# A two-layer graph network and a hypergraph layer on one core: the first two blocks' h by row tiles, and the last pair of chunks by column halves

**Profiler page.** One profiled execution on the slowest core, in us unless ns is written; L12 is line 12 of the kernel. 1 busy time (PEld: TensorE's weight loads), 2 busy tenths in 40 slices (PEclk: granted clock), 3 DMA queues, 4 the chain that ended last, 5 costly groups with the idle time before them and its releaser, 6 DMA issues.

```text
span 1171.3 us, 14935 instructions
## 1 busy us (share of the span) xinstructions
PE 1161.0 (99%) x5365; PEld 968.1 (83%) x5365; DVE 991.5 (85%) x924; ACT 629.7 (54%) x847; POOL 56.5 (5%) x106
## 2 busy tenths in 40 slices
PE   8999999999999999999999999999999999999998
PEld 7888888888888888888888888888888888888886
DVE  8988977878787787888989889787999889888986
ACT  6556655556565643354454544545676666665331
POOL 0000000000000000000000000000000000000000
PEclk9999999999999999999999999999999999999999
DMA  9688988888898869889898999999999999998640
GB/s 328 191 262 314 316 314 322 298 312 295 318 333 303 313 209 313 311 317 318 304 336 301 324 329 308 329 310 354 392 371 373 359 382 366 345 392 300 221 162 36
DMA packets 101017, 359.64 MB, mean 307 GB/s; under 512 B 11152, under 2 KB 11728, under 8 KB 100944
## 3 DMA queue, kind: packets, MB, share of 16 engines
q1 hardware_dynamic: 87744, 312.25, 74.6%
q0 software_dynamic: 12912, 46.18, 11.1%
q10 hardware_dynamic: 288, 0.26, 0.1%
HBM read 303.04 MB, written 55.61 MB: 306 GB/s over the span
## 4 chain that ended last, share of the span: by engine, by line
PE 97%; DVE 1%; DMA 1%; ACT 0%; issue 0%; SPq 0%; DVEq 0%; ACTq 0%
PE main L1241 31%; PE main L1242 30%; PE main L1243 30%; PE made L1241 1%; PE made L1243 1%; PE made L1242 1%; DMA raw<-inc_mem 1%; PE made L1327 1%; PE turned L1264 0%; DVE stats L846 0%; PE turned L1304 0%; DMA x_all<-x_rows 0%; ACT x_all L622 0%; ACT hi_last L759 0%; DVE h_head L838 0%; DVE made L1236 0%
## 5 line engine op out<-in xcount | busy, mean ns | idle before, releaser
L1243 PE MATMUL main<-lo,g_hi 128*128 128x512 f32 x1280 | 498.2, 389 | 0.0
L1241 PE MATMUL main<-hi,g_hi 128*128 128x512 f32 x1200 | 469.5, 391 | 0.0
L1242 PE MATMUL main<-hi,g_lo 128*128 128x512 f32 x1200 | 467.0, 389 | 0.0
L739 ACT ACTIVATE hi<-raw 128x1024 fp32r<-128x1024 f32 x256 | 270.4, 1059 | 276.6 <-PE main L1243 215.7
L838 DVE TENSOR_TENSOR lo<-raw,hi 128x1024 fp32r<-128x1024 f32 x256 | 313.0, 1223 | 122.7 <-PE main L1243 119.2
L1243 PEld LDWEIGHTS main<-lo,g_hi 128*128 128x128 f32 x1280 | 240.3, 188 | 50.4
L1241 PEld LDWEIGHTS main<-hi,g_hi 128*128 128x128 f32 x1200 | 225.3, 188 | 47.5 <-issue 0.6
L1242 PEld LDWEIGHTS main<-hi,g_lo 128*128 128x128 f32 x1200 | 225.4, 188 | 45.2
L916 DVE SCALAR_TENSOR_TENSOR acc<-raw,acc 128x1024 f32<-128x1024 f32 x120 | 146.2, 1218 | 0.7
L1241 PE MATMUL main<-hi_last,g_hi 128*128 128x512 f32 x336 | 131.0, 390 | 0.2 <-ACT hi_last L759 0.2
L1242 PE MATMUL main<-hi_last,g_lo 128*128 128x512 f32 x336 | 130.7, 389 | 0.0
(11 more groups left out here) (158 smaller groups left out, 1118.4 us busy)
## 6 DMA issues: line engine op xcount, KB each, us to landing
raw<-adj_t SPq DMA_DIRECT2D x280, 512.0 KB, 5.9
rows_late<-adj_rows SPq DMA_DIRECT2D x64, 512.0 KB, 8.1
inc_mem<-made SPq DMA_DIRECT2D x46, 512.0 KB, 6.5
nat<-adj_rows SPq DMA_DIRECT2D x32, 512.0 KB, 5.6
xblk<-adj_rows SPq DMA_DIRECT2D x32, 512.0 KB, 5.8
h_old<-h_mem POOLq DMA_DIRECT2D x28, 512.0 KB, 7.2
raw_first<-inc_mem SPq DMA_DIRECT2D x22, 512.0 KB, 6.7
raw_first<-adj_t SPq DMA_DIRECT2D x22, 512.0 KB, 6.1
```

Source lines behind the costliest of these rows:

```text
L739: nc.scalar.activation(hi_at(n), raw_at(n), ACT.Copy).then_inc(hi_ready, 1)
L1241: nc.tensor.matmul(dest, stationary[HI], moving[HI], start=start, stop=False)
L1242: nc.tensor.matmul(dest, stationary[LO], moving[HI], start=False, stop=False)
L1243: return nc.tensor.matmul(dest, stationary[HI], moving[LO], start=False, stop=stop)
```

**Old kernel.**

- median of 3 runs: 1175.41 us (1174.51 to 1176.16)
- the profiled execution's own time: 1173.12 us
- its span: 1171.3 us
- TensorE busy: 1161.0 us (99%)
- VectorE busy: 991.5 us (85%)
- ScalarE busy: 629.7 us (54%)
- GpSimd busy: 56.5 us (5%)
- granted TensorE clock, mean: 0.998

**Reference program.**

```python
h = jnp.maximum(_layernorm(x, axis=-1), 0.0)          # x: 4096 x 256, adj: 4096 x 4096
for W in (W1, W2):                                    # W: 512 x 256
    h = relu(concatenate([h, adj @ h], axis=1) @ W)
x = x + h
h = jnp.maximum(_layernorm(x, axis=-1), 0.0)
head = (adj > 0).astype(f32)
head = head / jnp.maximum(jnp.sqrt(jnp.sum(head * head, axis=-1, keepdims=True)), 1e-12)
inc = adj + head
return x + (inc @ h) / jnp.sum(inc, axis=-1, keepdims=True)
```

**Modification.** In the head, h of blocks 0 and 1 is made by row tiles of 128 instead of halves: four tiles in four banks, each transposed, split and multiplied by itself. VectorE scales (without the relu) some row tiles of blocks 0 to 2 (`SCALED`), and the relu is then taken in the split. The low parts of the four weight pieces are computed by GpSimd. TensorE warms up with 14 matmuls instead of 16 and multiplies with W_a (`head_times_wa`) directly after each of the first two blocks' made products, ahead of the next transposes. VectorE's order in the first three blocks is rewritten: only the first tile's sums of the next block stand ahead of h, and the other sums, `split_chunk` and `count_chunk` behind it. At the end, the last pair's products with k = 1 are taken in two halves of the columns into the banks `turned`; what the earlier pairs summed for k = 1 is scaled and added beforehand. The store of the output block before the last goes out from SyncE's queue instead of GpSimd's. In the diff, which is set four spaces to the left, the semaphores' declarations (`kept_ready`, `scaled`), VectorE's removed `split_w` and the waits that only count anew are left out.

```diff
-WARM = 16
+WARM = 14
...
-HALVED = 2
+BY_TILE = 2
+SCALED = {0: (1, 2, 3), 1: (1, 3), 2: (1, 3)}
+SCALED_ALL = sum(len(tiles) for tiles in SCALED.values())
+LAST_PARTS = ((0, slice(0, BW)), (1, slice(0, BW // 2)), (1, slice(BW // 2, BW)))
...
     def head_h_of(b):
...
-    def half_of(ap, half):
-        return ap[:, :, half * (BW // 2):(half + 1) * (BW // 2)]
-    def half_turned(half):
-        return half_of(main[:, 1, :, :] if half else turned[:, :, :], half)
+    def tile_of(ap, t):
+        return ap[:, :, t * P:(t + 1) * P]
+    def tile_turned(t):
+        bank = (turned[:, 0, :], turned[:, 1, :], main[:, 1, 0, :], main[:, 1, 1, :])[t]
+        return bank[:, 0:K * P].rearrange("p (k n) -> p k n", k=K)
+    def scaled_before(b):
+        return sum(len(tiles) for a, tiles in SCALED.items() if a < b)
+    def normed_before(b):
+        return IT * b - scaled_before(b)
     def tiles(b):
...
                 late += 1
-        for k in range(K):
-            sp.wait_ge(xblk_ready, 2 * NB + k)
-            sp.dma_start(out[NB - 1, :, k * BW:(k + 1) * BW], x_last[:, k, :]).then_inc(last_stored, 16)
-        sp.wait_ge(last_stored, 16 * K)
+        sp.wait_ge(xblk_ready, 2 * NB - 1)
+        sp.dma_start(out[NB - 2, :, :], xblk[:, :, :].rearrange("p k n -> p (k n)")).then_inc(last_stored, 16)
+        for n, (k, columns) in enumerate(LAST_PARTS):
+            sp.wait_ge(xblk_ready, 2 * NB + n)
+            sp.dma_start(out[NB - 1, :, k * BW + columns.start:k * BW + columns.stop], x_last[:, k, columns]
+                         ).then_inc(last_stored, 16)
+        sp.wait_ge(last_stored, 16 * (1 + len(LAST_PARTS)))
     @block.gpsimd
     def _(pool):
...
+        def split_w(n):
+            place = W_ORDER[n][1]
+            pool.wait_ge(w_hi_ready, n + 1)
+            nc.gpsimd.tensor_tensor(w_of[place][LO], w_raw[n], w_of[place][HI].bitcast(f32), ALU.subtract
+                                    ).then_inc(w_lo_ready, 1)
+        split_w(0)
...
             pool.dma_start(w_raw[n], w[W_ORDER[n][0], :, :, :]).then_inc(w_loaded[n], 16)
+        for n in range(1, 4):
+            split_w(n)
         def load_h(q, k):
...
                 pool.dma_start(rd_last, rd_mem[b:b + 1, :].partition_broadcast(P)).then_inc(last_loaded, 16)
-            if b:
+            if 1 <= b < NB - 1:
...
     @block.scalar
...
         def head_norm(b):
...
             for t in range(IT):
+                if t in SCALED.get(b, ()):
+                    continue
...
-        def half_h(b, half):
-            if half == 0:
-                act.wait_ge(first_turned, b + 1)
+        def tile_h(b, t):
+            if t < IT - 1:
+                act.wait_ge(first_turned, (IT - 1) * b + t + 1)
...
                 act.wait_ge(turned_done, b + 1)
-            nc.scalar.activation(half_of(head_h_of(b)[HI], half), half_turned(half), ACT.Copy
-                                 ).then_inc(first_hi if half == 0 else h_hi_ready, 1)
+            nc.scalar.activation(tile_of(head_h_of(b)[HI], t), tile_turned(t), ACT.Relu
+                                 ).then_inc(first_hi if t < IT - 1 else h_hi_ready, 1)
         def head_h(b):
-            if b == 0:
-                return
-            if b < HALVED:
-                for half in range(2):
-                    half_h(b, half)
-                return
...
             nc.scalar.activation(head_part(HI, b).rearrange("p (k n) -> p k n", k=K), turned[:, :, :],
-                                 ACT.Copy).then_inc(h_hi_ready, 1)
+                                 ACT.Relu if b in SCALED else ACT.Copy).then_inc(h_hi_ready, 1)
         def head_g(b):
...
         head_norm(0)
-        half_h(0, 0)
+        for t in range(IT):
+            tile_h(0, t)
+        split_w(1)
         ln_root(2, OTHER)
-        half_h(0, 1)
-        split_w(1)
-        for b in range(NB):
+        head_g(0)
+        head_norm(1)
+        split_chunk(0)
+        for t in range(IT):
+            tile_h(1, t)
+        split_chunk(1)
+        ln_root(3, TWO)
+        head_g(1)
+        head_norm(2)
+        split_w(2)
+        for b in range(2, NB):
...
         def head_sums(b):
...
-        def half_h(b, half):
-            if half == 0:
-                dve.wait_ge(first_hi, b + 1)
+        def scale_x(b):
+            dve.wait_ge(rstd_ready, b // 2 + 2 if b else 1)
+            for t in SCALED[b]:
+                n = b % 2 * IT + t
+                nc.vector.tensor_scalar(x_all[:, b, t, :], x_all[:, b, t, :], rstd[:, n:n + 1], shift[:, n:n + 1],
+                                        ALU.mult, ALU.add).then_inc(scaled, 1)
+        def tile_h(b, t):
+            if t < IT - 1:
+                dve.wait_ge(first_hi, (IT - 1) * b + t + 1)
...
                 dve.wait_ge(h_hi_ready, b + 1)
-            high, low = (half_of(part, half) for part in head_h_of(b))
-            lo_of(low, half_turned(half), high).then_inc(first_lo if half == 0 else h_lo_ready, 1)
+            high, low = (tile_of(part, t) for part in head_h_of(b))
+            lo_of(low, tile_turned(t), high, relu=True).then_inc(first_lo if t < IT - 1 else h_lo_ready, 1)
         def head_h(b):
-            if b == 0:
-                return
-            if b < HALVED:
-                for half in range(2):
-                    half_h(b, half)
-                return
             dve.wait_ge(h_hi_ready, b + 1)
-            lo_of(head_part(LO, b).rearrange("p (k n) -> p k n", k=K), turned[:, :, :],
-                  head_part(HI, b).rearrange("p (k n) -> p k n", k=K)).then_inc(h_lo_ready, 1)
+            high, low = head_h_of(b)
+            lo_of(low, turned[:, :, :], high, relu=b in SCALED).then_inc(h_lo_ready, 1)
         def head_g(b):
...
         ln_rstd(1, ONE)
-        split_w(0)
+        scale_x(0)
         dve.wait_ge(x_loaded[0], 16)
-        ln_stats(head_sums(1), 2, OTHER)
-        half_h(0, 0)
+        ln_sums([x_all[:, 1, 0, :]], IT)
+        for t in range(IT):
+            tile_h(0, t)
+        ln_stats(ln_sums([x_all[:, 1, t, :] for t in range(1, IT)], IT + 1), 2, OTHER)
         ln_rstd(2, OTHER)
-        half_h(0, 1)
-        split_w(1)
-        for b in range(NB):
+        scale_x(1)
+        head_g(0)
+        dve.wait_ge(x_loaded[1], 16)
+        ln_sums([x_all[:, 2, 0, :]])
+        for t in range(IT):
+            tile_h(1, t)
+        ln_sums([x_all[:, 2, t, :] for t in range(1, IT)], 1)
+        ln_stats(head_sums(3), 3, TWO)
+        split_chunk(0)
+        dve.wait_ge(normed, normed_before(2))
+        ln_rstd(3, TWO)
+        scale_x(2)
+        split_chunk(1)
+        count_chunk(0)
+        head_g(1)
+        head_h(2)
+        count_chunk(1)
+        for b in range(2, NB):
...
             stats_now = b % 2 == 0 and b + 2 < NB
-            head_h(b)
+            if b > 2:
+                head_h(b)
...
+        result = nat[:, :, :].rearrange("p t d -> p (t d)").rearrange("p (k n) -> p k n", k=K)
...
         dve.wait_ge(xblk_ready, 2 * NB - 1)
-        for k in range(K):
+        dve.wait_ge(chunk_done, 3 * CHUNKS - 2)
+        nc.vector.tensor_tensor(result[:, 1, :], main[:, 1, 1, :], rd_last, ALU.mult).then_inc(product, 1)
+        dve.wait_ge(product, NB)
+        nc.vector.tensor_tensor(x_last[:, 1, :], result[:, 1, :], x_last[:, 1, :], ALU.add).then_inc(kept_ready, 1)
+        for n, (k, columns) in enumerate(LAST_PARTS):
+            dve.wait_ge(group_done, n + 1)
             if k == 0:
-                dve.wait_ge(group_done, NB)
+                source = main[:, 1, 0, :]
             else:
-                dve.wait_ge(chunk_done, 3 * CHUNKS)
-            result = nat[:, 2 * k:2 * k + 2, :].rearrange("p t d -> p (t d)")
-            nc.vector.tensor_tensor(result, main[:, 1, k, :], rd_last, ALU.mult).then_inc(product, 1)
-            dve.wait_ge(product, NB + k)
-            nc.vector.tensor_tensor(x_last[:, k, :], result, x_last[:, k, :], ALU.add).then_inc(xblk_ready, 1)
+                source = turned[:, n - 1, columns]
+                dve.wait_ge(kept_ready, 1)
+            nc.vector.tensor_tensor(result[:, k, columns], source, rd_last[:, columns], ALU.mult).then_inc(product, 1)
+            dve.wait_ge(product, NB + n + 1)
+            nc.vector.tensor_tensor(x_last[:, k, columns], result[:, k, columns], x_last[:, k, columns], ALU.add
+                                    ).then_inc(xblk_ready, 1)
     @block.tensor
     def _(pe):
...
-        def times_wb(dest, h, halved=0):
+        def times_wb(dest, h, by_tile=0):
             for t in range(IT):
-                if halved and t == 0:
-                    pe.wait_ge(first_lo, halved)
-                if halved and t == IT // 2:
-                    pe.wait_ge(h_lo_ready, halved)
+                if by_tile and t < IT - 1:
+                    pe.wait_ge(first_lo, (IT - 1) * (by_tile - 1) + t + 1)
+                if by_tile and t == IT - 1:
+                    pe.wait_ge(h_lo_ready, by_tile)
...
         def head_turn(b):
...
                 pe.wait_ge(h_lo_ready, b)
```

(75 more changed lines are left out.)

**Outcome.** New time over old: 0.9971, so close to no change.

The changed kernel takes 1170.97 us (median of 8 runs, 1170.67 to 1172.18) against 1174.84 us (8 runs, 1172.88 to 1176.16): a ratio of 0.9971, 95% interval 0.9961 to 0.9982. By the ratio that is 3.4 us less, 2.1 to 4.6 us by its interval. The profiled execution took 1170.68 us, with a span of 1168.9 us; that of the kernel before, 1173.12 us, was one of its faster ones, so the two spans differ by only 2.4 us.

What follows compares the result with a forecast made beforehand. The prediction took TensorE as busy from the third block's transposes to the end, so only head and tail could move: 1175.4 - 1.5 (head) - 0.7 (tail) = 1173.2 us, range 1171.6 to 1175.0.

Steps and rivals of the forecast that it cites:

- the starting value: Time of the kernel before, 1175.4 us, from which the prediction subtracted its head and tail gains.
- The tail's sum: After the last product: halves, more matmuls and a smaller last store together were to gain 0.7 us.
- VectorE's last two operations: After the last product: multiplication and addition of 0.68 and 0.69 us become some 0.36 us each, 0.65 us gained.
- the dearer half-width products: At the end: twenty-four matmuls of half the columns at 0.12 us instead of twelve at 0.23 cost 0.15 us.
- a smaller store: At the end: the last store is half as large, perhaps 0.2 us gained.
- The head's gain: Before TensorE's unbroken stretch of work: an earlier start, less what VectorE hands back, was to gain 1.5 us.
- 2 us gained: In the head: chunk 0's products were to begin about 2 us earlier, net of the third block's late statistics.
- up to 0.5 us handed back: In the head: VectorE, the tight engine with a postponed count before the fourth block's h, returns up to 0.5 us.
- The first made product: In the head: by row tiles it was to start at about 8.6 us instead of 10.18, 1.55 us earlier.
- TensorE's wait ahead of the second block's made products: In the head: this wait was to fall from 2.05 us to about 0.4 us.
- The third block's normalization: In the head: its shift was to come at about 22.2 us, the block's transposes about 1.5 us behind TensorE.
- 1.5 us of slack between them: In the kernel before, VectorE's h of the fourth block was ready 1.5 us before TensorE's use of it.

**Why the prediction missed.**

The prediction was 1173.2 us, with a range of 1171.6 to 1175.0; the kernel takes 1170.97. It had the direction and too small a size, 2.2 us against 3.4 by the ratio, and it had the shares wrong: it put 1.5 us on the head, which brought about nothing, and 0.7 us on the end, which brought 2.4. That the direction came out right is owed for the most part to a term that it didn't have. Of the distance in the time itself, 0.6 us is the starting value (1175.4 us, the median of 3 runs, against 1174.84).

**The main cause: GpSimd ended its program too late, and that set the end of the span.** In every profile in which GpSimd's last wait came late, the span ended 8.3 to 8.4 us behind it, with nothing in between that the timeline shows: 8.3 us in the kernel before (GpSimd's store of the output block before the last landed at 1163.0, span 1171.3), 8.3 us with the head alone changed (1163.1, 1171.4), 8.4 us when GpSimd's store was put back into the changed kernel, 8.4 us when GpSimd only waited for VectorE until 1165.02 and stored nothing. With that store put back, the changed kernel took 1173.53 us, a ratio of 0.9998 to the kernel before: all of the gain gone. With that store alone moved to SyncE in the kernel before, it took 1172.55 us against 1174.89, a ratio of 0.9986 (0.9977 to 0.9995), 1.6 us less. What GpSimd does in these 8.4 us the trace does not show; that they hang on its last wait is shown, their content is not.

**The tail's sum left this term out.** For the end of the kernel the prediction counted VectorE's last two operations (0.65 us), the dearer half-width products (0.15 us against) and a smaller store (0.2 us), in all 0.7 us; the move of GpSimd's store to SyncE, which is part of the change, got no term. The sizes of what it counted were fair: with only the store moved, 4.0 us were left behind the last product, and 3.1 us with the halves and the smaller last store as well, 0.9 us less. But by this sum the kernel before should have ended at about 1169.9: last addition at 1167.33, 2.1 us until the store landed, and 0.5 us to the span's end as in the changed kernel. It ended at 1171.3. These 1.4 us stood open in the profile of before, and the step that failed is that they weren't looked for: the chain of waits ended with VectorE's addition at 1167.33 and was taken for the whole end. Without the store's move the halves bring nothing, as the kernel with GpSimd's store put back shows (1173.53 us against 1173.9). The changed end on the old head brought a ratio of 0.998, 2.35 us, against the forecast 0.7.

**The head's gain was forecast at 1.5 us (2 us gained, up to 0.5 us handed back) and is about nothing.** With the changed head alone the kernel took 1173.45 us against 1173.9, a ratio of 0.9997 (0.9988 to 1.0006), so at most 1.4 us less. In the traces 1.1 us was gained at chunk 0's products, and more than that was handed back. Three terms:

- The first made product was put at 8.6 us and came at 9.58. One reason is that VectorE's three scalings (128x256) and GpSimd's low part of W met. In the changed kernel VectorE's three took 2.01 us from 6.76, one of them 1.36 us and the others 0.41, while GpSimd was at its subtraction from 7.00 for 1.30 us. In the kernel in which GpSimd only waits at the end, GpSimd's subtraction had finished before (6.43 plus 1.26 us), and the same three took 1.11 us:

```profile
...
6.43 1.26 POOL L512 TENSOR_TENSOR w_b<-xblk,w_b 128x512 fp32r<-128x512 f32 x1 [4.86 <-ACT w_b L641]
...
7.82 1.11 DVE L914 TENSOR_SCALAR x_all<-x_all,rstd,shift 128x256 f32<-128x256 f32 x3
...
```

The page "SBUF — State Buffer" of the Trainium skill (Terms) describes a pair of ports that VectorE and GpSimd arbitrate for, held for a whole instruction while the loser "fully blocks"; the 1.36 us beside the 0.41 agrees. From the start of the scalings to the first made product it was 2.82 us in the one (6.76 to 9.58) and 2.18 in the other (7.82 to 10.00), so the meeting accounts for about 0.6 us of the 1.0.

- TensorE's wait ahead of the second block's made products was put at 0.4 us and was 0.37. The third block's normalization was rightly seen to come late: its shift at 22.78 us (forecast 22.2), and TensorE waited 1.18 us for its transposes (forecast about 1.5), which began at 23.72.

- The step that failed in the head is what VectorE hands back behind that: "up to 0.5 us". At the fourth block's transposes the lead over the kernel before was 0.97 us, at the fifth's it was -0.32, so 1.29 us were handed back, in waits for the low part of chunk 3 and for h of the fourth block. The prediction's own figures don't give 0.5: with products that come 2 us earlier, an h of the fourth block that comes 1.2 us later, and 1.5 us of slack between them, 1.7 us are left to wait, unless VectorE itself runs ahead, for which it had no figure. VectorE did not run ahead: that h came 1.55 us later (39.23 instead of 37.68). And chunk 3's low part, which stands in the same order of VectorE ahead of that h, was left out. With 2.2 us of counting taken from VectorE in that stretch, both waits vanished, the fifth block's transposes began at 42.33 us instead of 43.48, 1.15 us earlier, with a span 1.1 us shorter (1167.8 against 1168.9).

**What remains between 2.4 and 3.4 us stays open.** The two profiled spans differ by 2.4 us, the ratio says 3.4 (2.1 to 4.6). The times hint that the new head makes the longer executions rarer: in one series 16 of 33 runs of the kernel before took over 1174 us, 1 of 11 with the head alone changed, and 2 of 11 of the changed kernel with GpSimd's store put back. A fall of TensorE's granted clock is one candidate. With the old head it fell in two of three profiles, once to 0.57 over 20 to 24 us behind a wait of 2.06 us, once to 0.50 over 12 to 14 us behind a wait of 1.01 us; the first cost 1.48 us (4.43 instead of 2.95 us for the same products). In all five profiles with the new head it stayed at 1.00 there. But the profiles are few, and the mean granted clock of single runs can't decide it, because it is lowered behind the last product too. In the profile of the kernel before the mean is 0.998, and yet the clock was at 1.00 in every window up to 1166 us and fell only when TensorE had finished (window, its length, busy time and instructions of TensorE, its weight loads, VectorE, ScalarE and GpSimd, granted clock, share of the transfers, GB/s):

```profile
...
1164.00:1166.00 2.00, 1.80 (x8) 1.15 (x7) 1.38 (x3) 0.00 (x0) 0.00 (x0) 1.00 0.00 0
1166.00:1168.00 2.00, 0.00 (x0) 0.00 (x0) 1.29 (x2) 0.00 (x0) 0.00 (x0) 0.95 0.35 131
1168.00:1170.00 2.00, 0.00 (x0) 0.00 (x0) 0.00 (x0) 0.00 (x0) 0.00 (x0) 0.50 0.35 131
...
```

With the new head and GpSimd's bare late wait, 6 of 11 runs have a mean of 0.998 as well. No experiment isolated the clock, and the head's own ratio (0.9997, with 1 in the interval) doesn't prove a gain.

**What to carry to other kernels.**

Add up the end of the span from the last visible instruction to its last microsecond, with the stores' landing; what doesn't add up belongs to an engine that looks finished. Here GpSimd needed 8.4 us behind its last wait, so where an engine has such a long closing, give it no late work, not even a wait. And a lead at one engine is worth only the slack of the next: in the kernel before VectorE was idle for about 1 us in 10 behind the third block (9.79 us busy from 30 to 40 us, 8.61 from 40 to 50), and work of VectorE's that was moved behind the critical step made it the new wait two blocks later. So carry the sum on until the leads and lags are steady.

**What the runs showed of the hardware.**

- GpSimd's last wait to the span's end took 8.3, 8.3, 8.4 and 8.4 us in four kernels, with a transfer of its own or without. Where GpSimd had no late wait and SyncE's was the last, the span ended about 0.5 us after SyncE's last store had landed (changed kernel: issued at 1166.7, landed 1.7 us later, span 1168.9).
- A VectorE scaling of 128x256 took 0.41 us alone and 1.36 us while GpSimd computed a 128x512 subtraction; the subtractions of the first two weight pieces took GpSimd 1.26 to 1.41 us, that of a later one 1.94, against 0.68 us on VectorE.
- TensorE's granted clock fell to its lower level, 0.50, in the head of single executions behind waits of 1.01 and 2.06 us of an engine that had been at 1.00; products with 256 columns then followed one another at 0.21 us instead of 0.12. In the profile of the kernel before, a wait of 2.05 us at the place of the second one was followed by no fall.
- From SyncE's queue a 512 KB store landed after 2.6 to 2.7 us, a 256 KB one after 2.0 to 2.1 us, a 128 KB one after 1.7 to 1.8 us; from GpSimd's queue the 512 KB store took 2.9 us.
